# Value products of both images of four heads in one run of 32 matmuls

### What does this kernel compute?

```python
att = softmax(einsum('bshd,bthd->bhst', q, k) / sqrt(16))
msa = einsum('bhst,bthd->bshd', att, v)
...
w = softmax(einsum('bhsd,bhtd->bhst', q, k) / sqrt(16))
a = einsum('bhst,bhtd->bhsd', w, v)
```

### What does the change do?

`probs` holds four quads in place of two. The products with the values are made for both images of a `four` at once, in a run of 32 matmuls, after the third step of quads 2 and 4 and once after the last step. In a quad the maxima's products of three steps stand as two after the first scores and one after the second; before, one stood ahead of each of the scores of the last three steps. The result tile `res` becomes `yg` (the sum is made in place), so GpSimd waits for the store of the unit before ahead of `yg`. VectorE no longer waits for the row norm's shift ahead of the embedding.

```diff
--- before.py
+++ after.py
@@ -222,7 +222,7 @@
         minus_ident = sb("minus_ident", [P, P], BF16)
         mparts = [sb(f"mparts{s}", [PARTS * HEADS, W], BF16) for s in (1, 2)]
         val = [sb(f"val{s}", [P, NT, HEADS, 2 * DH]) for s in (1, 2)]
-        probs = sb("probs", [P, 2, 2, 4, S])
+        probs = sb("probs", [P, 2 * IMGS, 2, 4, S])
         attT = sb("attT", [P, FOURS, IMGS, S])
         rden = sb("rden", [P, NT, HEADS])
         att = sb("att", [P, NT, D])
@@ -247,7 +247,7 @@
         y = sb("y", [P, NT, D])
         yn = sb("yn", [P, NT, D])
         yg = sb("yg", [P, NT, D])
-        res = sb("res", [P, NT, D])
+        res = yg
 
         mx_bank = [bank("mx_bank0"), bank("mx_bank1")]
         sc_bank = [bank("sc_bank0"), bank("sc_bank1")]
@@ -412,6 +412,8 @@
                                                 down_b[:].unsqueeze(1).broadcast_to((P, 2, D)),
                                                 ALU.add).then_inc(y_done, 1)
                     scales_and_shifts(2, u, mvy_done, epsy_added, rstdy_done, shifty_done)
+                    if above(32 * u):
+                        pool.wait_ge(stored, 32 * u)
                     for b in range(IMGS):
                         pool.wait_ge(yn_done, NT * u + 2 * b + 2)
                         nc.gpsimd.tensor_tensor(image(yg, b), image(yn, b),
@@ -426,8 +428,6 @@
                 if B.c1:
                     scales_and_shifts(0, i, mv_done[0], eps_added[0], rstd_done[0], shift_done[0])
                 if B.c3:
-                    if above(32 * u):
-                        pool.wait_ge(stored, 32 * u)
                     for b in range(IMGS):
                         pool.wait_ge(yg_done, IMGS * u + b + 1)
                         nc.gpsimd.tensor_tensor(image(res, b), image(yg, b), image(h2b, b),
@@ -498,15 +498,15 @@
                                    av_bank[four % 2][:, 0:W]).then_inc(av_read, 1)
 
                 for q in range(QUADS):
-                    if above(QUADS * number + q - 1):
-
-                        act.wait_ge(av_full, QUADS * number + q - 1)
+                    if above(QUADS * number + q - 3):
+
+                        act.wait_ge(av_full, QUADS * number + q - 3)
                     for j in range(4):
                         hp, T = j // 2, j % 2
                         step = 4 * q + j
                         act.wait_ge(sc_full, STEPS * number + step + 1)
                         nc.scalar.activation(
-                            probs[0:ROWS[T], q % 2, T, 2 * hp:2 * hp + 2, :],
+                            probs[0:ROWS[T], q % (2 * IMGS), T, 2 * hp:2 * hp + 2, :],
                             sc_bank[step % 2][0:ROWS[T], 0:2 * S].rearrange("p (h s) -> p h s", h=2),
                             ACT.Exp, scale=float(DH) ** -0.5).then_inc(exp_done, 1)
                         if j == 0 and q in (3, 5):
@@ -787,8 +787,6 @@
                         dve.wait_ge(h1_done, IMGS * i + b + 1)
                         row_statistics(h1_next, i, bst_done[0], tiles()[2 * b:2 * b + 2])
                     row_aggregates(0, i, bst_done[0], mv_done[0])
-                if B.c1:
-                    dve.wait_ge(shift_done[0], i + 1)
                 if B.e:
                     if B.a:
                         dve.wait_ge(tok_kept, i + 2)
@@ -902,8 +900,6 @@
                     for j in range(4):
                         step = 4 * q + j
                         b, h0, T = step_of(step)
-                        if maxima is not None and j > 0:
-                            for_maxima(maxima, AHEAD + 3 * q + j - 1)
                         if scores is not None:
                             s, u, number, lent = scores
                             if step == 0:
@@ -916,26 +912,29 @@
                                     part(stack_k[s], KM, h0 + h, b, COLS[T]),
                                     part(stack_q[s], KM, h0 + h, b, slice(0, S)), start=True, stop=True)
                             last.then_inc(sc_full, 1)
-                        if scores is not None and q > 0 and j % 2 == 1:
-                            times_values(scores, q - 1, j // 2)
+                        if maxima is not None and j < 2:
+                            for n in ((0, 1), (2,))[j]:
+                                for_maxima(maxima, AHEAD + 3 * q + n)
+                        if scores is not None and q > 0 and q % IMGS == 0 and j == 2:
+                            times_values(scores, q // IMGS - 1)
                         between(step)
 
-            def times_values(scores, q, T):
-
+            def times_values(scores, four):
 
                 s, u, number, lent = scores
-                four, b = divmod(q, IMGS)
-                if T == 0:
-                    pe.wait_ge(exp_done, STEPS * number + 4 * (q + 1))
-                    if b == 0 and four != 1 and above(FOURS * number + four // 2):
-                        pe.wait_ge(av_read, FOURS * number + four // 2)
-                    if b == 0 and four == 1 and above(lent):
-                        pe.wait_ge(read[LENT], lent)
-                for h in range(4):
-                    last = nc.tensor.matmul(av_bank[four % 2][2 * DH * h:2 * DH * (h + 1), b * S:(b + 1) * S],
-                                            val[s][:, 2 * b + T, 4 * four + h, :],
-                                            probs[:, q % 2, T, h, :], start=T == 0, stop=T == 1)
-                if T == 1:
+                pe.wait_ge(exp_done, STEPS * number + 4 * IMGS * (four + 1))
+                if four != 1 and above(FOURS * number + four // 2):
+                    pe.wait_ge(av_read, FOURS * number + four // 2)
+                if four == 1 and above(lent):
+                    pe.wait_ge(read[LENT], lent)
+                for b in range(IMGS):
+                    for T in range(2):
+                        for h in range(4):
+                            last = nc.tensor.matmul(
+                                av_bank[four % 2][2 * DH * h:2 * DH * (h + 1), b * S:(b + 1) * S],
+                                val[s][:, 2 * b + T, 4 * four + h, :],
+                                probs[:, (IMGS * four + b) % (2 * IMGS), T, h, :],
+                                start=T == 0, stop=T == 1)
                     last.then_inc(av_full, 1)
 
             def attention_rows(B, s, four, number):
@@ -1036,8 +1035,7 @@
                 core(scores, maxima, beside)
                 if scores is not None:
                     attention_rows(B, s, 1, scores[2])
-                    times_values(scores, QUADS - 1, 0)
-                    times_values(scores, QUADS - 1, 1)
+                    times_values(scores, FOURS - 1)
                 if maxima is not None:
                     max_columns(B, 1 - s, maxima[2])
                 if scores is not None:
```

### What did one profiled run look like?

One profiled execution on the slowest core, in us unless ns is written; L12 is line 12 of the kernel. 1 busy time (PEld: TensorE's weight loads), 2 busy tenths in 40 slices (PEclk: granted clock), 3 DMA queues, 4 the chain that ended last, 5 costly groups with the idle time before them and its releaser, 6 DMA issues.

```text
span 4433.7 us, 118621 instructions
## 1 busy us (share of the span) xinstructions
PE 4136.1 (93%) x37256; PEld 2885.0 (65%) x37256; DVE 2843.0 (64%) x8798; ACT 2590.6 (58%) x6081; POOL 2115.8 (48%) x2759
## 2 busy tenths in 40 slices
PE   6999999999999999999999999999999999999986
PEld 4666666666666666666666666666666666666653
DVE  3666666666666666666666666666666666666662
ACT  1465565666566556566566556556656666656653
POOL 3444554544544544544544445445445445545532
PEclk7999999999999999999999999999999999999997
DMA  3345445445445545544544544544554454454431
GB/s 95 79 75 84 78 71 85 80 67 85 82 66 84 82 69 82 77 76 79 78 78 76 79 79 75 78 82 75 76 83 75 74 84 78 71 84 79 69 51 26
DMA packets 384896, 337.45 MB, mean 76 GB/s; under 512 B 51792, under 2 KB 376528, under 8 KB 376528
## 3 DMA queue, kind: packets, MB, share of 16 engines
q1 hardware_dynamic: 384848, 336.83, 46.2%
HBM read 81.23 MB, written 19.37 MB: 23 GB/s over the span
## 4 chain that ended last, share of the span: by engine, by line
PE 76%; ACT 8%; DVE 6%; issue 6%; POOL 3%; ACTq 0%; SPq 0%; DVEq 0%; DMA 0%; POOLq 0%
PE sc_bank L914 12%; PE mx_bank L892 12%; PE work L1021 11%; PE av_bank L935 10%; PE work L979 7%; PE work L990 6%; PE work L946 5%; PE work L935 5%; PE work L966 3%; PE work L1001 2%; DVE maxes L650 2%; PE work L1122 2%; ACT xn L550 2%; ACT probs L508 2%; ACT attT L497 1%
## 5 line engine op out<-in xcount | busy, mean ns | idle before, releaser
L650 DVE TENSOR_REDUCE maxes<-mx_bank 128x2 f32<-128x394 f32 (+1 forms) x3072 | 1644.9, 560 | 785.2 <-PE mx_bank L892 763.1
L508 ACT ACTIVATE probs<-sc_bank 128x394 f32<-128x394 f32 (+1 forms) x3072 | 1437.2, 499 | 477.5 <-PE sc_bank L914 470.0
L914 PE MATMUL sc_bank<-stack_q,stack_k 99*128 99x197 bf16 (+1 forms) x6144 | 1035.7, 251 | 62.8 <-ACT probs L508 58.8
L892 PE MATMUL mx_bank<-stack_k,stack_q 96*128 96x197 bf16 (+1 forms) x6144 | 1018.5, 252 | 64.3 <-DVE maxes L650 54.2
L380 POOL TENSOR_TENSOR parts<-rest,ones 128x394 bf16<-128x394 f32 x384 | 324.0, 844 | 1079.4 <-DVE rest L693 1079.4
L892 PEld LDWEIGHTS mx_bank<-stack_k,stack_q 96*128 96x128 bf16 (+1 forms) x6144 | 542.2, 106 | 422.8 <-issue 201.8
L914 PEld LDWEIGHTS sc_bank<-stack_q,stack_k 99*128 99x128 bf16 (+1 forms) x6144 | 532.4, 106 | 313.2 <-ACT probs L508 252.7
L1021 PE MATMUL work<-const,xin 128*128 128x192 f32 (+1 forms) x3072 | 544.9, 327 | 0.8 <-DVE down_b L640 0.7
L935 PE MATMUL av_bank<-probs,val 128*32 128x197 f32 x8192 | 528.2, 341 | 0.0
L1021 PEld LDWEIGHTS work<-const,xin 128*128 128x128 f32 (+1 forms) x3072 | 456.7, 166 | 28.4 <-issue 1.3
L693 DVE SCALAR_TENSOR_TENSOR rest<-work,const,parts 128x394 f32<-128x394 f32 x384 | 231.7, 616 | 333.6 <-ACT parts L524 333.6
(11 more groups left out here) (123 smaller groups left out, 6170.0 us busy)
## 6 DMA issues: line engine op xcount, KB each, us to landing
xin<-x_dram SPq DMA_DIRECT2D x64, 1182.0 KB, 5.2
stack_q<-parts SPq DMA_DIRECT2D x768, 98.5 KB, 3.6
stack_k<-parts SPq DMA_DIRECT2D x768, 98.5 KB, 4.9
stack_q<-parts SPq DMA_DIRECT2D x768, 49.2 KB, 4.4
stack_k<-parts SPq DMA_DIRECT2D x768, 49.2 KB, 2.4
out_dram<-res SPq DMA_DIRECT2D x64, 192.0 KB
out_dram<-res SPq DMA_DIRECT2D x64, 103.5 KB
const<-const_dram SPq DMA_DIRECT2D x1, 3683.0 KB, 11.8
```

Source lines behind the costliest of these rows:

```text
L508: nc.scalar.activation(probs[0:ROWS[T], q % 2, T, 2 * hp:2 * hp + 2, :], sc_bank[step % 2][0:ROWS[T], 0:2 * S].rearrange("p (h s) -> p h s ...
L650: nc.vector.tensor_reduce(maxes[0:ROWS[T], 2 * b + T, h:h + 2], mx_bank[step % 2][0:ROWS[T], 0:2 * S].rearrange("p (h s) -> p h s", h=2), ...
L892: last = nc.tensor.matmul(mx_bank[step % 2][0:ROWS[T], h * S:(h + 1) * S], part(stack_q[s], KS, h0 + h, b, COLS[T]), part(stack_k[s], KS, ...
L914: last = nc.tensor.matmul(sc_bank[step % 2][0:ROWS[T], h * S:(h + 1) * S], part(stack_k[s], KM, h0 + h, b, COLS[T]), part(stack_q[s], KM, ...
```

### How long did it take before?

| | |
|---|---|
| time, median of 3 runs | 4431.18 us (4431.14 to 4435.88) |
| the profiled execution: time / span | 4435.49 us / 4433.7 us |
| granted TensorE clock, mean | 0.985 |
| TensorE busy | 4136.1 us, 93% |
| VectorE / ScalarE / GpSimd busy | 2843.0 / 2590.6 / 2115.8 us |
| chain that ended last | PE 76%, ACT 8%, DVE 6%, issue 6%, POOL 3% |
| first core of one turn, 2224.45 to 2242.29 us | 17.84 us; PE busy 17.07, DVE 13.22, ACT 12.92 |
| second core of it, 2256.58 to 2275.50 us | 18.92 us; PE busy 18.18, DVE 13.29, ACT 13.42 |

### What was expected?

It took TensorE as nearly the only bound before, but expected waits between TensorE and ScalarE to outweigh the saving: 0.9 us a turn, 58 us over 64 turns, giving 4490 us, range 4370 to 4575.

### Faster or slower?

The edit cost 10.8% of the run time.

The kernel after takes 4916.1 us (median of 4 runs, 4903.28 to 4920.09) against 4433.53 us before: ratio 1.1082, 95% interval 1.1059 to 1.1106. It is 483 us slower, at a mean granted TensorE clock of 0.931 (0.985 before) in the profiled execution.

What follows compares the result with a forecast made beforehand.

Steps and rivals of the forecast that it cites:

- The saving of a longer run: Value products on TensorE: a run of 32 takes 1.44 us, four runs of 8 take 1.92; saves 1.28 us a core.
- ScalarE starves during a run and TensorE waits for it after: Scores loop: in each 1.44 us run ScalarE has two banks, about 0.9 us of work; a step takes at least 0.44.
- Followed, the first core ends 1.0 us later, the second 0.3 us: Both cores followed through 24 steps: about 1.0 and 0.3 us later; with some overlap 0.9 us a turn.
- The step that failed outright: Unstated, in both cores: TensorE's durations taken at the full clock throughout, with nothing put for a fall.
- VectorE's dropped wait is off the path: VectorE's wait for the row norm's shift, ahead of the embedding: dropping it is off the slower path; no size given.

### Why was the prediction wrong?

The main cause of the measured outcome: both rearrangements of TensorE's instructions, the value products joined into runs of 32 and the maxima's products paired, put them in an order in which TensorE stands behind waits; and where the value products are joined, its clock falls as well. A turn of the loop, one of 64, holds two attentions, called cores here. Of the 483 us, some 282 are longer cores at the full clock (less the small gain between them), where the prediction had 58, and some 207 come from falls of the clock, where it had nothing. Each rearrangement alone is enough for more than half: the maxima's products paired, with the runs of 8 kept, took 4722.69 us (291 above before), and the clock did not fall in the steady turns; the runs of 32, with the maxima one by one, took 4681.48 us (249 above), with a fall of the clock in 82 of 108 cores.

Point by point:

- *The saving of a longer run* (a run of 32 in 1.44 us) was sized rightly: 1.47 us measured at the full clock. The saving does not show in the time: with the runs of 32 as the larger change and the maxima one by one, the cores grew by 0.83 and 1.33 us at the full clock, as TensorE waits in the places that the short runs have left.
- *ScalarE starves during a run and TensorE waits for it after* was right in kind and in sign: the exponentials' wait for scores rose from 470.0 to 922.1 us. With the runs of 32 as the larger change (and the maxima one by one), TensorE's wait for ScalarE's exponentials rose from 58.8 to 193.3 us. Another wait that the short runs had covered was not in the sum: for VectorE's statistics of an image, 40.8 us there and 37.1 in the kernel after, against 3.0 before.
- *Followed, the first core ends 1.0 us later, the second 0.3 us* was mis-sized: at the full clock it was 1.80 and 2.89 us. The part that was too small is the paired maxima, which the prediction named in half a sentence without a price of its own. With them as the only change the cores grew by 1.74 and 2.78 us. The second core suffers most because VectorE has two other operations ahead of the maxima in its order, so TensorE waits 1.13 us with other work behind the wait, and then some 0.3 us again and again further on.
- *The step that failed outright* was silent: the sum took TensorE's durations at the full clock throughout and put nothing for a fall. Before, the clock had not fallen in any steady turn. After, the granted clock fell to half (1.2 of 2.4 GHz) in 45 of 52 first cores and 46 of 51 second ones. There the run of 32 took 2.79 us. A kernel that does the same and 6,144 small matmuls of filler more kept its clock at 0.988 and took 4810.86 us, 105 less than without; the filler itself costs about 100 us in the cores, so the clock was worth about 205 us.
- *VectorE's dropped wait is off the path* was nearly right: with the dropped wait, the larger buffer of probabilities and the shared result tile alone, and the rest as before, the kernel took 4418.28 us, 0.31% less than before.

The two losses at the full clock do not add: paired maxima alone cost 4.52 us a turn in the cores, runs of 32 alone 2.16 (its second core from only two cores without a fall), both 4.69. TensorE's wait for ScalarE is 193.3 us with the runs of 32 alone and 108.6 us with both: while TensorE waits for VectorE, ScalarE seems to catch up, which was argued from these waits and not tried by itself.

On the clock, the Trainium skill's page "TensorE: Matmul & The Clock Gate" says, in the section "A second HAM failure mode: psum-queue depth-cycling", that short pauses between groups of matmuls, when a kernel goes round the PSUM banks, can make the clock swing between its two levels. The kernel after agrees in that its clock swings: 91 stretches at half clock between 300 and 4150 us, with scores and maxima going round two banks each. But going round the banks with pauses is not enough: the kernel before has the same banks, and with the maxima paired alone TensorE waits 249.2 us for VectorE (54.2 before), and in neither did the clock fall in these turns. It is not a matter of idle time alone, as the last section shows.

### What carries over to other kernels?

A short run with a fixed cost between two waits may be the filler that keeps a two-bank loop going; before joining such runs, ask what the engine does in the places they leave. On an engine that works in program order, an instruction moved earlier brings its wait along: check what the engine that frees its bank has ahead in its own order, and what ready work would stand behind the wait. Where TensorE's margin is thin, put a price on the lower clock as well, and look at the granted clock before comparing durations.

### What did the runs show of the hardware?

Which kernel's clock falls is not told by how long TensorE stands busy. The first 6.18 us of a second core, by window: runs of 8 with paired maxima, in a core whose clock does not fall; then runs of 32 with the maxima one by one, in a second core whose clock falls at the end of this window, and in another of the same kernel whose clock does not fall at all.

```profile
2261.63:2267.81 6.18, 4.85 (x41) 3.09 (x39) 3.77 (x11) 3.59 (x8) 3.42 (x5) 1.00 0.00 0
```

```profile
2382.12:2388.30 6.18, 5.18 (x41) 3.73 (x40) 5.01 (x13) 4.48 (x10) 4.76 (x6) 1.00 0.00 0
2240.43:2246.61 6.18, 5.18 (x41) 3.73 (x40) 5.02 (x13) 4.48 (x10) 4.76 (x6) 1.00 0.00 0
```

The one that is busy for the least time, 4.85 us, keeps its clock; of the two that are busy for 5.18 us, one loses it and one does not. A busy time in the records says little about the amount of work: a lone pair of scores is recorded with 0.34 us, though the next pair may start 0.18 us behind it. What exactly the chip goes by was not tried and stays open.

The same core of the same kernel comes in two lengths, as its clock falls or not: 20.88 us at a granted clock of 1.00 and 23.34 us at 0.85 for a first core of the kernel after. A mean over the turns hides that; windows with the granted clock beside them show it.
